# Reading a finished sum ahead of the next high part, and a layernorm's statistics in two blocks

## What was changed

In ScalarE's list of a slot, the copy of `ysum` now stands ahead of the high part of the slot after the next. The statistics of the entry layernorm (of `x`) are made in two calls of four tiles each, `E_bn` two ticks ahead of where the whole block was and `E_bn2` in its old slot. Each call now aggregates its own four tiles, and the second makes the variance. The second layernorm (`B_bn`) makes both calls in one slot.

```diff
@@ class Plan
     def later(self, s, ticks):
         want = self.tick(s) + ticks
+        while self.tick(s) > want:
+            s -= 1
         while self.tick(s) < want:
             s += 1
         return s
@@ def entry(self, g)
-        self.put("E_bn", g, s)
+        self.put("E_bn", g, self.later(s, -2))
+        self.put("E_bn2", g, s)
         self.put("E_root", g, self.later(s, 2))
@@ VectorE
-            def statistics(i, n, src, ready, at_least):
-
-                for h, ts, _ in HALVES:
-                    dve.wait_ge(ready[h], at_least)
-                    for t in range(NT)[ts]:
-                        b = nc.vector.bn_stats(bn6[i][:, t, :], src[:, t, :])
+            def statistics(i, n, h, src, ready, at_least):
+
+                ts = HALVES[h][1]
+                dve.wait_ge(ready[h], at_least)
+                for t in range(NT)[ts]:
+                    b = nc.vector.bn_stats(bn6[i][:, t, :], src[:, t, :])
                 b.then_inc(bn_done[i], 1)
-                dve.wait_ge(bn_done[i], n + 1)
-                for t in range(NT):
+                dve.wait_ge(bn_done[i], 2 * n + h + 1)
+                for t in range(NT)[ts]:
                     m = nc.vector.bn_aggr(mean[i][:, t, 0:2], bn6[i][:, t, :])
                 m.then_inc(mean_done[i], 1)
-                dve.wait_ge(mean_done[i], n + 1)
-                nc.vector.tensor_reduce(var[i][:, :], mean[i][:, :, 1:3], AX, ALU.add).then_inc(var_done[i], 1)
+                if h == 1:
+                    dve.wait_ge(mean_done[i], 2 * n + 2)
+                    nc.vector.tensor_reduce(var[i][:, :], mean[i][:, :, 1:3], AX, ALU.add)\
+                        .then_inc(var_done[i], 1)
@@
                 for g in plan.due("B_bn", s):
-                    statistics(1, plan.nth("B_bn", g), x1_sb[g % 4], stage_read, stage_nth["B_z", g] + 1)
+                    for h in range(2):
+                        statistics(1, plan.nth("B_bn", g), h, x1_sb[g % 4], stage_read, stage_nth["B_z", g] + 1)
@@
-                for g in plan.due("E_bn", s):
-                    n = plan.nth("E_bn", g)
-                    statistics(0, n, x_sb[g % 2], [x_in[g % 2]] * 2, 16 * (g // 2 + 1))
+                for h, step in enumerate(["E_bn", "E_bn2"]):
+                    for g in plan.due(step, s):
+                        statistics(0, plan.nth(step, g), h, x_sb[g % 2], [x_in[g % 2]] * 2, 16 * (g // 2 + 1))
@@ ScalarE
             for s in range(plan.first, plan.end):
-                if 0 <= s + HI_AHEAD < SLOTS:
-                    high_part(s + HI_AHEAD)
-
                 for f, g in plan.due("y", s):
                     ...
                         nc.scalar.activation(yt[:, cols], ysum[:, cols], ACT.Relu if f in (1, 2) else ACT.Copy)\
                             .then_inc(y_read[h], 1)
+                if 0 <= s + HI_AHEAD < SLOTS:
+                    high_part(s + HI_AHEAD)
+
                 for g in plan.due("B_root", s):
```

## What the kernel has to compute

```python
def _L0_gnn_ref(embeddings, adjacency_matrix, cost_matrix, W, b):
    degree = adjacency_matrix.sum(axis=-1)[:, :, None]
    sum_neighbors = jnp.einsum('bid,bij->bjd', embeddings, cost_matrix) / degree
    concatenated = jnp.concatenate([embeddings, sum_neighbors], axis=-1)
    out = jnp.einsum('bnk,dk->bnd', concatenated, W) + b
    return jax.nn.relu(out)

def _adapt_conv(h, edge_weight, W, b, is_last):
    h = h @ W + b
    norm = jnp.linalg.norm(h, axis=-1, keepdims=True)
    nh = h / jnp.maximum(norm, EPS)
    cos = jnp.einsum('bij,bkj->bik', nh, nh)
    ew = edge_weight * cos
    h = jnp.einsum('bpq,bqc->bpc', ew, h)
    if not is_last:
        h = jax.nn.relu(h)
    return h

h = jnp.maximum(_layernorm(x, axis=-1), 0.0)
x = x + _L0_gnn_ref(h, adj, adj, L0_gnn_W, L0_gnn_b)
h = jnp.maximum(_layernorm(x, axis=-1), 0.0)
x = x + _L1_gnn_ref(h, adj, ...)      # three _adapt_conv, W0, W1, W2
```

## Where the time went without the edit

| | |
|---|---|
| time, median of 3 | 841.12 us (837.56 to 841.33) |
| the profiled execution | 840.54 us, span 838.8 us |
| TensorE matmuls busy | 765.8 us (91%) |
| VectorE busy | 629.3 us (75%) |
| ScalarE busy | 515.1 us (61%) |
| GpSimd busy | 503.1 us (60%) |
| granted TensorE clock | 0.976 of full speed |
| chain that ended last | PE 52%, DVE 26%, ACT 11%, issue 8%, POOL 2% |

### Its profile

The page is one execution under the profiler, slowest core; times in us unless marked ns, Lnnn a source line. Parts: engine busy times, 40 slices in busy tenths (PEclk is TensorE's granted clock), DMA queues, the critical chain, the costliest instruction groups (busy, mean ns, idle before and its releaser), DMA issues.

```text
span 838.8 us, 11770 instructions
## 1 busy us (share of the span) xinstructions
PE 765.8 (91%) x3712; PEld 622.2 (74%) x3712; DVE 629.3 (75%) x1348; ACT 515.1 (61%) x1273; POOL 503.1 (60%) x388
## 2 busy tenths in 40 slices
PE   4958789899999999989899999989989999999997
PEld 3756578677777788867687788768777778888775
DVE  5858567869989677677888866778888867767774
ACT  6744655666694666657767555566668466565562
POOL 0006368751626888773363678876163678888886
PEclk9979999999999999999999999999999999999999
DMA  8982000004442260001543442000444220000001
GB/s 331 363 315 76 1 0 1 1 1 159 172 147 101 101 225 1 2 1 52 202 148 121 156 141 86 2 1 1 151 152 175 101 101 25 2 1 1 1 0 51
DMA packets 34254, 76.91 MB, mean 92 GB/s; under 512 B 1296, under 2 KB 17680, under 8 KB 34192
## 3 DMA queue, kind: packets, MB, share of 16 engines
q1 hardware_dynamic: 34192, 76.16, 25.5%
HBM read 71.96 MB, written 4.19 MB: 91 GB/s over the span
## 4 chain that ended last, share of the span: by engine, by line
PE 52%; DVE 26%; ACT 11%; issue 8%; POOL 2%; DMA 1%; ACTq 0%; DVEq 0%; POOLq 0%
PE gram L367 20%; PE ysum L389 17%; DVE ew L472 7%; PE ysum L398 7%; PE stage L414 6%; DVE sta_lo L604 4%; PE stage L416 3%; ACT mov_hi L640 3%; ACT val L658 3%; DVE mov_lo L481 3%; DVE bn L489 3%; ACT squares L724 2%; POOL mov_lo L762 2%; ACT yt L694 1%; DVE pair L503 1%
## 5 line engine op out<-in xcount | busy, mean ns | idle before, releaser
L762 POOL TENSOR_TENSOR mov_lo<-ew,mov_hi 128x512 fp32r<-128x512 f32 x384 | 502.9, 1335 | 327.9 <-ACT mov_hi L640 267.3
L640 ACT ACTIVATE mov_hi<-ew 128x512 fp32r<-128x512 f32 x384 | 228.9, 629 | 263.2 <-DVE ew L472 205.2
L472 DVE SCALAR_TENSOR_TENSOR ew<-gram,rnorm,adjt_sb 128x512 f32<-128x512 f32 x384 | 267.5, 742 | 91.5 <-PE gram L367 79.5
L389 PE MATMUL ysum<-mov_hi,sta_hi 128*128 128x512 f32 x512 | 176.0, 414 | 29.1 <-ACT yt L694 22.0
L389 PE MATMUL ysum<-mov_hi,sta_lo 128*128 128x512 f32 x512 | 165.4, 394 | 0.0
L398 PE MATMUL ysum<-mov_lo,sta_hi 128*128 128x512 f32 x512 | 158.2, 391 | 2.1 <-POOL mov_lo L762 1.4
L389 PEld LDWEIGHTS ysum<-mov_hi,sta_hi 128*128 128x128 f32 x512 | 91.2, 190 | 58.5 <-issue 38.7
L367 PE MATMUL gram<-ht_hi,ht_lo 128*128 128x512 f32 x384 | 127.2, 403 | 4.1 <-DVE ew L472 3.8
L367 PE MATMUL gram<-ht_lo,ht_hi 128*128 128x512 f32 x384 | 128.9, 397 | 0.0
L367 PE MATMUL gram<-ht_hi 128*128 128x512 f32 x384 | 124.7, 396 | 0.0
L398 PEld LDWEIGHTS ysum<-mov_lo,sta_hi 128*128 128x128 f32 x512 | 95.7, 188 | 26.1 <-POOL mov_lo L762 3.1
(11 more groups left out here) (43 smaller groups left out, 621.5 us busy)
## 6 DMA issues: line engine op xcount, KB each, us to landing
adj_sb<-in_adj SPq DMA_DIRECT2D x32, 1024.0 KB, 5.0
adjt_sb<-in_adj_t SPq DMA_DIRECT2D x32, 1024.0 KB, 4.8
x_sb<-in_x SPq DMA_DIRECT2D x8, 512.0 KB, 6.6
out<-x_sb SPq DMA_DIRECT2D x8, 512.0 KB, 3.2
cst<-in_consts SPq DMA_DIRECT2D x1, 640.0 KB, 5.0
```

Of the source, the lines that this page charges most:

```text
L389: mm = nc.tensor.matmul(ysum[:, part], sta[:, q * P:(q + 1) * P], mov_hi[:, s % RING_HI, part], start=(q == 0 and sta is hi), stop=False)
L472: nc.vector.scalar_tensor_tensor(out=ew[:, c % RING_EW, cols], in0=gram[:, c % 2, cols], scalar=rnorm[plan.cos_index[f, g] % 4][:, q:q + 1 ...
L640: nc.scalar.activation(mov_hi[:, s % RING_HI, cols], ew[:, c % RING_EW, cols], ACT.Copy)\
L762: nc.gpsimd.tensor_tensor(mov_lo[:, s % RING_LO, cols], ew[:, c % RING_EW, cols], mov_hi[:, s % RING_HI, cols].bitcast(F32), ALU.subtract)\
```

## On the chip

New time over old: 0.9888, so faster.

| | before | changed |
|---|---|---|
| time, median of 5 runs each | 841.33 us (837.56 to 841.95) | 832.69 us (830.35 to 833.14) |
| profiled execution, span | 838.8 us | 831.0 us |
| TensorE waited for the copy of `ysum` | 22.0 us, 17 times | 4.9 us, 7 times |
| TensorE's matmuls waited for `ew` | 3.8 us, 4 times | 10.0 us, 10 times |
| mean granted TensorE clock | 0.976 | 0.986 |

The changed kernel takes 0.9888 of the time of before, with a 95% interval of 0.9867 to 0.9908. That is 9.4 us less by the ratio and 8.6 us by the two medians.

A forecast was written before the change was run, and what follows sets the result against it. TensorE's waits for the copy of ysum, 22.0 of 838.8 us, were the target. Per period 1.4 + 1.1 + 0.9 = 3.4 us, about 10 over three, less a third: about 6.5 of 841.1, so 834.5 us, range 829 to 840.5.

The forecast's parts named there:

- the two small waits of a period: TensorE's other two waits for the copy per period, sharing 1.4 us, with mov_hi ahead; 0.9 us counted as recovered.
- A third of the 10 us: Of about 10 us recovered, a third returns as waits for ew, VectorE being full near boundaries; about 6.5 us left.
- the three periods: Three periods like the one of 201 us examined, each counted at 3.4 us recovered, together about 10 us.
- The way to the other side: Late mov_hi delays GpSimd's low part and next cosines, 0.3 us at most of 31 boundaries; about 846 us; slower 0.07.

## Looking back

### Why the prediction was right in its total and wrong in two of its terms

The main cause of the measured outcome, 832.69 us against 841.33 (ratio 0.9888, 0.9867 to 0.9908), is that ScalarE reads `ysum` before it makes the next high part. With that swap alone the kernel took 833.22 us (ratio 0.9896); with the statistics in two blocks alone it did not move (ratio 0.9999, 0.9977 to 1.0021). TensorE's wait for the copy fell from 22.0 to 4.9 us. Below, the lead is how much earlier the changed kernel starts the same copy of `ysum` than the kernel before, in the two profiled executions.

1. *The copy hangs behind `ew` and `mov_hi` for no reason of its data, so reading first frees TensorE.* This held. ScalarE now waits for TensorE at 29 of the 32 phase ends, where before it did so at 9.

2. *At the entry boundary, where the statistics of the next graph stand ahead of the copy's chain, the early four tiles delay one `ew` by about 1.2 us, and 1.4 us of 2.9 are recovered.* The delay was as said: `ew` began 1.2 us after the statistics did (155.77 to 156.96), and TensorE waited 0.99 us for it there, 1.32 and 0.97 us at the other two. But 2.9 less 1.2 is 1.7 and not 1.4, and the lead grew by 1.8 us up to the copy at each of the three. The term was also too small because it stopped at the copy: by the copy of the next phase two of the three boundaries had yielded 3.4 and 3.3 us and the third 2.3. The third is the one after which the kernel before had kept its full clock.

3. *The step that was missing: the clock.* The prediction priced a wait at its own length. Behind five of its six idle stretches of 2.3 to 2.9 us TensorE ran part of the next slot at half clock, and the same work took up to 5.72 us instead of 4.11. With ten idle-filling matmuls at six phase ends, and no other edit, the old kernel fell to 0.9941 of its time (0.9920 to 0.9961), 5.0 us. So about half of the 9.4 us can be had with the waits left as they are, and comes from the clock. The split between the two is an estimate, because the terms need not add, and the interval of the 5.0 us is 3.3 to 6.7. The busy times point the same way: with the same 3712 matmuls TensorE was busy for 759.5 us instead of 765.8, while its idle time fell only from 73.0 to 71.5 us. Both are rough readings, but they say that nearly as much idle time of other kinds appeared as the 17.1 us of wait for the copy that went. The Trainium skill, "TensorE: Matmul & The Clock Gate", Part 1 on the clock gate, puts it as "the default state is throttled, and activity releases the throttle". That the same 8 us ran at 1.00 of the clock instead of 0.79 once idle time was filled with needless matmuls agrees with it.

4. *At the boundary where a high part of 1.13 us stands straight ahead of the copy, a wait of 2.31 us falls by 1.1 us; the two small waits of a period give 0.9.* At the waits themselves this held. The three waits of the first kind fell from 2.28, 2.31 and 2.30 us to 1.26, 1.25 and 1.26, and the small ones, 1.4 us in each period of 200 us (the work of two graphs), all but went, more than the 0.9 counted. Little of it was kept: from the copy before the wait of 2.31 us to the copy after it the lead rose only from 6.39 to 6.45 us. Ahead of the wait 1.2 us were lost in the plain sum, whose low parts came late (step 5). The wait gave 1.1 us and the clock 1.6 us more (the next slot took 4.10 us instead of 5.69). Then TensorE, now early, waited 1.17 us for VectorE's residual sum of another graph, for which the prediction had no term.

5. *`mov_hi` behind the copy costs nothing.* This step failed. The argument looked at TensorE, which indeed has other work first. It left out VectorE, which makes the low part of a plain sum in program order ahead of `val`, the step that frees the buffer `stage` for TensorE's next product. There it waited 1.70 us, and TensorE 1.20 us behind it. With the high parts of plain sums left ahead of the copy, and those of convolutions behind, the kernel took 825.21 us, 7.5 us less than the changed one. It won back 1.0 us over the plain sum ahead of the wait in step 4 and 1.8 us over the next plain sum, where the 1.20 us stood. The 7.5 us are the price of the step charged at nothing.

6. *A third of the 10 us comes back as waits for `ew`.* This held in size. TensorE's matmuls waited 10.0 us for it instead of 3.8, 6.2 us more. But 3.3 of these are the three waits behind the early statistics, which step 2 had charged already; the other 2.9 us answer to the forecast's third. What it did not name came back beside them: 3.4 us for the residual sum and 3.6 us for `val`.

That the forecast of 6.5 us less was near the measured 8.6 to 9.4 us is in part luck, because omissions pulled against each other. Left out of the gain were the clock (about 5 us), 0.4 us at each of the three entry boundaries, and the 2.2 us of wait for the copy that lie outside the three periods. Left out of the cost were the late high parts of plain sums, 7.5 us. The way to the other side, a delay through the low parts at most boundaries, named a delay of the right kind, put it on GpSimd instead of VectorE, and held only where a plain sum follows.

### What to carry to other kernels

When an engine serves a queue in program order, put the item that another engine is waiting for ahead of the item whose own input may be late, but decide it for each kind of slot: here the same swap gained where the displaced item depended on a late product, and cost 7.5 us where its input was long there. Follow the displaced item to every reader, not only to the busiest engine, since an in-order engine passes its delay on to unrelated work. And price TensorE's waits from the rows behind them as well: compare how long the same instructions take after the wait and elsewhere, and look at the granted clock of that stretch.

### What the runs showed of the hardware

Idle stretches of TensorE of 1.8 to 2.9 us were often, but not always, followed by half clock. In the profile of the kernel before it was so after five of six (2.3 to 2.9 us), and the one exception had the longest wait of all, 2.87 us. With the statistics in two blocks and the old order it was again five of six: waits of 1.82 and 1.84 us at 361 and 562 us were followed by a clock of 0.83 over 10 us, one of 1.84 us at 160 us by 1.00. With four needless copies ahead of the real one at four phase ends, waits of 2.4 us split two and two: 3.5 and 4.0 us of cost with half clock, 2.4 and 2.5 us with full. None of the twelve waits of 1.24 to 1.26 us for the copy, three in each of four kernels, was followed by half clock.

In 22 runs of the kernel before, the mean clock lay between 0.971 and 0.981 and the time between 843.80 and 837.62 us, the lowest clocks with the longest times. It is likely, but not shown, that part of what looks like noise of that kernel is how many of its waits cost the clock. The kernel with the high parts of plain sums ahead, whose longest wait for the copy is 1.3 us, spread by 0.7 us in its four runs, where the kernel before spread by 4.4 in its first five and by 6.2 in 22.
